# Four attention layers on one core: the eight-head layers as one unrolled series with an order per engine, the one-head layers as one series

### What does this kernel compute?

```python
def layer_0(x, adj, ...):                      # heads of 32 features
    nx = _ln(x, ln1_g, ln1_b)
    q, k, v = (split_heads(nx @ w + b) for w, b in ((wq, bq), (wk, bk), (wv, bv)))
    bias = jnp.where(adj > 0, 0.1 * adj * adj, -jnp.inf)[:, None]
    attn = softmax(einsum('bhqd,bhkd->bhqk', q, k) / sqrt(32) + bias)
    x1 = x + (merge_heads(einsum('bhqk,bhkd->bhqd', attn, v)) @ wo + bo)
    return x1 + gelu(_ln(x1, ln2_g, ln2_b) @ w1 + b1) @ w2 + b2

def layer_1_and_2(x, adj, ...):                # one head of 256 features
    sc = where(adj == 0, -inf, einsum('bld,bmd->blm', x @ Wq, x @ Wk) / 16)
    return layer_norm(x + einsum('blm,bmd->bld', softmax(sc), x @ Wv) @ Wo + bo, gamma, beta)

def layer_3(x, adj, ...):                      # heads of 32 features
    scores = where(adj == 0, -inf, einsum('bnhd,bmhd->bhnm', q, k) / sqrt(32))
    h = merge_heads(einsum('bhnm,bmhd->bnhd', softmax(scores), v)) @ Wo + bo
    return layer_norm(h + x, gamma, beta)
```

### Which lines change?

The eight-head layers lose the first block, the loop and the common steps. Each becomes one unrolled series over 8 graphs by units of four items, in which each engine has an order of its own, written out below. The output rows of a graph are spread over 16 units (one every second unit), so they run into the next graph's; in the last graph there is one to a unit. The two parts of a tile's heads stand side by side, so that three pairs of instructions of 128x128 (scaling and low part on DVE, high part on ACT) become one of 128x256 each; the edge bias takes one POOL instruction less; the ring of transposed items has 5 slots in place of 6, the ring of input rows 6 in place of 3. The two one-head layers become one series of 16 rounds with the weights of both loaded together; the rows of layer 2 are loaded once those of layer 1 are stored.

```diff
--- before.py
+++ after.py
...
+HALF = TILES // 2
+UNITS = GROUPS * TILES
+LAST = BATCH * UNITS
 RING = 3
-TURN_LAG = 2
-VALUE_LAG = 6
-HEADS_LAG = VALUE_LAG + 2
-P_SLOTS = 6
+P_SLOTS = 5
 VALUE_TILES = BANK // DIM
 VALUE_UNITS = TILES // VALUE_TILES
-LATE = 16
-EARLY = TILES // 2
 MOVES = 3 * GROUP
-INPUT_RING = 3
+INPUT_RING = 6
+HEADS_RING = TILES + 1
 BLOCKS = [("k", 0), ("k", 1), ("q", 0), ("q", 1)]
-SIDE = {step: ("block", n) for n, step in enumerate((1, 5, 9, 13))}
-TURN_STEP = 17
-SIDE |= {TURN_STEP + 2 * t: ("turn", t) for t in range(TILES)}
-SIDE |= {GROUP_ITEMS + step: ("block", 4 + n) for n, step in enumerate((1, 3, 9, 13))}
-SIDE |= {GROUP_ITEMS + step: ("value", n) for n, step in enumerate((5, 17, 21, 25))}
-FACTOR_STEP = GROUP_ITEMS + VALUE_LAG + 2
-SIDE |= {FACTOR_STEP + 4 * t: ("factor", t) for t in range(TILES)}
-SIDE |= {FACTOR_STEP + 3 + 4 * t: ("output", t) for t in range(TILES)}
-def on_act(n):
-    return n % 2 == 0 or n % 4 == 3
+FIRST_UNIT = HALF - UNITS
+OUTPUT_LAG = TILES + HALF
+def first_work(unit):
+    g, u = divmod(unit, UNITS)
+    if u < HALF:
+        return ("block", TILES * g + HALF + u) if 0 <= g < BATCH else None
+    if not 0 <= g + 1 < BATCH:
+        return None
+    if u < 2 * HALF:
+        return "turn", TILES * (g + 1) + 2 * (u - HALF)
+    if u < 3 * HALF:
+        return "block", TILES * (g + 1) + u - 2 * HALF
+    return "value", VALUE_UNITS * (g + 1) + u - 3 * HALF
+def second_work(unit):
+    work = first_work(unit)
+    return ("turn", work[1] + 1) if work and work[0] == "turn" else None
+def output_tile(unit):
+    for g in range(BATCH):
+        t, rest = divmod(unit - UNITS * g - OUTPUT_LAG, 1 if g == BATCH - 1 else 2)
+        if rest == 0 and 0 <= t < TILES:
+            return TILES * g + t
+    return None
+def penalty_tile(unit):
+    if unit < HALF:
+        if unit == FIRST_UNIT + 2:
+            return 0
+        return unit + HALF if 0 < unit + HALF < TILES else None
+    g, t = divmod(unit - TILES - 1, UNITS)
+    return TILES * (g + 1) + t if t < TILES and g + 1 < BATCH else None
+def on_act(half):
+    return half % TILES not in (1, 3)
...
-        heads_0, heads_1 = m.sb("heads_0", [P, TILES, P]), m.sb("heads_1", [P, 2, P])
+        heads = m.sb("heads", [P, HEADS_RING, GROUPS, P])
...
+        items = BATCH * ITEMS
+        tiles = BATCH * TILES
+        passes = range(FIRST_UNIT - 2, LAST + HALF + 4)
...
+        ahead = TILES + HALF + VALUE_UNITS
+        ahead_banks = [side, *turned]
...
+                        nc.gpsimd.tensor_scalar(edge[:], adj, 0.1 ** 0.5, 0.0, ALU.mult, ALU.add).then_inc(s_value, 1)
+                        pool.wait_ge(s_value, n + 1)
+                        nc.gpsimd.tensor_tensor(edge[:], edge[:], edge[:], ALU.mult).then_inc(s_squared, 1)
+                        pool.wait_ge(s_squared, n + 1)
+                        pool.wait_ge(s_mask, n + 1)
+                        nc.gpsimd.tensor_tensor(penalty[:, t, :], penalty[:, t, :], edge[:],
+                                                ALU.subtract).then_inc(s_penalty, 1)
...
-                            nc.gpsimd.tensor_scalar(edge[:], adj, 1.0, 0.0, ALU.mult, ALU.add).then_inc(s_value, 1)
-                            pool.wait_ge(s_value, n + 1)
-                            nc.gpsimd.tensor_tensor(edge[:], edge[:], edge[:], ALU.mult).then_inc(s_squared, 1)
-                            pool.wait_ge(s_squared, n + 1)
-                            nc.gpsimd.tensor_scalar(edge[:], edge[:], -0.1, 0.0, ALU.mult, ALU.add).then_inc(s_edge, 1)
-                            pool.wait_ge(s_edge, n + 1)
-                            pool.wait_ge(s_mask, n + 1)
-                            nc.gpsimd.tensor_tensor(penalty[:, t, :], penalty[:, t, :], edge[:],
-                                                    ALU.add).then_inc(s_penalty, 1)
...
+                for p in passes:
+                    half, item = 2 * GROUP * p, GROUP * p
+                    turn(half)
+                    turn(half + 1)
+                    weigh(p - 1)
+                    side_work(second_work(p))
+                    turn(half + 2)
+                    turn(half + 3)
+                    score(item + 4)
+                    factor(output_tile(p + 1))
+                    turn(half + 4)
+                    turn(half + 5)
+                    score(item + 5)
+                    output(output_tile(p))
+                    score(item + 6)
+                    turn(half + 6)
+                    turn(half + 7)
+                    side_work(first_work(p + 1))
+                    score(item + 7)
...
+                    nc.vector.tensor_tensor(pair, pair, side[:, 0:DIM], ALU.mult).then_inc(s_side_free, 1)
...
+                    nc.vector.tensor_tensor(heads_low[:], heads[:, n % HEADS_RING, :, :], heads_high[:].bitcast(F32),
+                                            ALU.subtract).then_inc(s_heads_low, 1)
...
+                for p in passes:
+                    half, item = 2 * GROUP * p, GROUP * p
+                    norm_input(first_work(p + 1))
+                    center_row(output_tile(p - 1))
+                    copy_half(dve, nc.vector.tensor_copy, half + 1, s_copied_dve)
+                    least(item + 3)
+                    low_heads(output_tile(p))
+                    measure_input(first_work(p + 2))
+                    finish(second_work(p))
+                    copy_half(dve, nc.vector.tensor_copy, half + 3, s_copied_dve)
+                    invert(output_tile(p + 2))
+                    least(item + 4)
+                    scale_heads(output_tile(p + 1))
+                    least(item + 5)
+                    add_output(output_tile(p))
+                    measure_input(second_work(p + 2))
+                    scale_row(output_tile(p - 1))
+                    norm_input(second_work(p + 1))
+                    measure_row(output_tile(p))
+                    least(item + 6)
+                    finish(first_work(p + 1))
...
+                    nc.scalar.copy(heads_high[:], heads[:, n % HEADS_RING, :, :]).then_inc(s_heads_high, 1)
...
+                for p in passes:
+                    half, item = 2 * GROUP * p, GROUP * p
+                    keep_heads(p - 2)
+                    copy_half(act, nc.scalar.copy, half - 6, s_copied_act)
+                    exponential(item - 1)
+                    copy_half(act, nc.scalar.copy, half - 4, s_copied_act)
+                    copy_half(act, nc.scalar.copy, half - 3, s_copied_act)
+                    exponential(item)
+                    high_heads(output_tile(p))
+                    copy_half(act, nc.scalar.copy, half - 2, s_copied_act)
+                    copy_half(act, nc.scalar.copy, half - 1, s_copied_act)
+                    round_side(first_work(p))
+                    exponential(item + 1)
+                    copy_half(act, nc.scalar.copy, half, s_copied_act)
+                    exponential(item + 2)
+                    round_side(second_work(p))
+                    make_mask(penalty_tile(p - 1))
         m.clear()
-        with nc.Fori(0, BATCH // SPAN) as span:
-            iteration([span * SPAN + g for g in range(SPAN)], (span * SPAN + SPAN) % BATCH, True)
-            m.clear()
...
-def single_head_layer(nc, tag, x_dram, adj_dram, ident_dram, w, out_dram):
+def single_head_layers(nc, tag, drams, adj_dram, ident_dram, packs):
+    LAYERS = len(packs)
+    ROUNDS = LAYERS * BATCH
...
-        def iteration(graphs, b_next, attend):
-            prepared = [*graphs[1:], b_next] if attend else [b_next]
-            items = SPAN * TILES if attend else 0
+        def iteration(attend):
+            prepared = list(range(1, ROUNDS)) if attend else [0]
+            items = ROUNDS * TILES if attend else 0
...
+                            layer, b = divmod(prepared[h], BATCH)
+                            if layer:
+                                for slot in s_out:
+                                    sp.wait_ge(slot, 16 * TILES * (prepared[h] - BATCH + 1) // len(s_out))
+                            sp.dma_start(x_in[:], view(drams[layer], b)).then_inc(s_x, 16)
                         if not attend:
...
-        iteration(None, 0, False)
+        iteration(False)
         m.clear()
-        with nc.Fori(0, BATCH // SPAN) as span:
-            iteration([span * SPAN + g for g in range(SPAN)], (span * SPAN + SPAN) % BATCH, True)
-            m.clear()
+        iteration(True)
+        m.clear()
...
-    single_head_layer(nc, "l1", after_0, adj, ident, packed("L1"), after_1)
-    single_head_layer(nc, "l2", after_1, adj, ident, packed("L2"), after_2)
+    single_head_layers(nc, "l1", [after_0, after_1, after_2], adj, ident, [packed("L1"), packed("L2")])
```

More of the change, by code:

```diff
@@ L400, in multi_head_layer @@
         s_x = [m.sem(f"x{i}") for i in range(INPUT_RING)]
-        s_adj = [m.sem(f"adj{i}") for i in range(EARLY)]
-        s_penalty, s_value, s_squared, s_edge, s_mask = (m.sem("penalty"), m.sem("value"), m.sem("squared"),
```

(71 more changed lines are left out.)

832 lines of the change are left out of this document (406 added, 426 removed).

### What does the profiler show before the change?

One profiled execution on the slowest core, in us unless ns is written; L12 is line 12 of the kernel. 1 busy time (PEld: TensorE's weight loads), 2 busy tenths in 40 slices (PEclk: granted clock), 3 DMA queues, 4 the chain that ended last, 5 costly groups with the idle time before them and its releaser, 6 DMA issues. The chain is left out here.

```text
span 4494.5 us, 104260 instructions
## 1 busy us (share of the span) xinstructions
PE 3986.1 (89%) x39376; PEld 3424.3 (76%) x39376; DVE 3201.1 (71%) x6654; ACT 2782.5 (62%) x5355; POOL 1667.8 (37%) x1372
## 2 busy tenths in 40 slices
PE   4899998999997798889899699896899998899998
PEld 3777776777776687778798698796677777677777
DVE  3888887788786576656566466564688788688787
ACT  3888887888886222233333233332788887788887
POOL 4334333333332111156566466564132222132222
PEclk9999999999999899989999899998999999999999
DMA  3323323323323111122232232332332332333332
GB/s 104 81 69 97 83 69 90 86 73 95 81 69 85 43 40 40 54 97 92 89 97 92 83 96 82 97 99 81 99 101 81 87 86 67 91 89 88 79 88 62
DMA packets 202146, 368.44 MB, mean 82 GB/s; under 512 B 31136, under 2 KB 140576, under 8 KB 201632
## 3 DMA queue, kind: packets, MB, share of 16 engines
q1 hardware_dynamic: 201632, 361.56, 28.3%
HBM read 212.55 MB, written 41.94 MB: 57 GB/s over the span
## 5 line engine op out<-in xcount | busy, mean ns | idle before, releaser
L767 DVE CUSTOM_DVE_ANT_0 l_probs<-l_scores,l_penalty 128x1024 f32<-128x1024 f32 x1024 | 1248.4, 1220 | 411.5 <-PE l_scores L636 407.4
L867 ACT ACTIVATE l_probs<-l_probs,l_row_min 128x1024 f32<-128x1024 f32 x1024 | 1194.2, 1166 | 162.3 <-DVE l_row_min L767 157.0
L654 PE MATMUL l_turned<-l_ident,l_probs 128*128 128x128 f32 x8192 | 1111.7, 276 | 153.4 <-ACT l_probs_t L712 119.8
L654 PEld LDWEIGHTS l_turned<-l_ident,l_probs 128*128 128x128 f32 x8192 | 929.1, 141 | 403.8 <-ACT l_probs L867 159.2
L712 ACT COPY l_probs_t<-l_turned 128x512 f32<-128x512 f32 x1536 | 859.2, 593 | 233.2 <-PE l_turned L654 230.7
L636 PE MATMUL l_scores<-l_k_stack,l_q_stack 96*128 96x512 f32 x2048 | 714.5, 431 | 46.1 <-PEq L75 23.9
L1315 POOL TENSOR_SCALAR l_penalty<-l_adj 128x1024 f32<-128x1024 int32 x132 | 481.9, 3650 | 339.2 <-DVE l_row_min L1483 322.5
L619 PE MATMUL l_summed<-l_probs_t,l_values 128*32 128x128 f32 x16384 | 501.9, 275 | 3.7 <-ACT l_probs_t L712 3.7
L580 POOL TENSOR_SCALAR l_penalty<-l_penalty 128x1024 f32<-128x1024 int32 x68 | 248.6, 3656 | 690.8 <-DMA l_penalty<-adj 686.7
L619 PEld LDWEIGHTS l_summed<-l_probs_t,l_values 128*32 128x32 f32 x16384 | 433.0, 110 | 46.9 <-issue 42.2
L1444 ACT ACTIVATE l_probs<-l_probs,l_row_min 128x1024 f32<-128x1024 f32 x128 | 147.4, 1151 | 508.7 <-DVE l_row_min L1483 508.7
(11 more groups left out here) (215 smaller groups left out, 8169.6 us busy)
## 6 DMA issues: line engine op xcount, KB each, us to landing
l_penalty<-adj SPq DMA_DIRECT2D x136, 512.0 KB, 4.0
l_adj<-adj SPq DMA_DIRECT2D x132, 512.0 KB, 3.5
l_k_stack<-l_part_high SPq DMA_DIRECT2D x272, 128.0 KB, 2.4
l_q_stack<-l_part_high SPq DMA_DIRECT2D x256, 128.0 KB, 2.4
l_x_in<-after SPq DMA_DIRECT2D x18, 1024.0 KB, 6.9
l_k_stack<-l_part_low SPq DMA_DIRECT2D x136, 128.0 KB, 2.4
l_q_stack<-l_part_low SPq DMA_DIRECT2D x128, 128.0 KB, 2.4
after<-l_result SPq DMA_DIRECT2D x128, 128.0 KB, 3.4
```

Source lines behind the costliest of these rows:

```text
L654: op = nc.tensor.transpose(turned[n % 2][:, j * P:(j + 1) * P], probs[:, item % RING, k * P:(k + 1) * P], ident[:])
L767: nc.vector.tensor_tensor_reduce(out=probs[:, step % RING, :], in0=scores[step % 2][:], in1=penalty[:, tile, :], scale=1.0, scalar=3.0e38, ...
L867: nc.scalar.activation(probs[:, item % RING, :], probs[:, item % RING, :], ACT.Exp, bias=row_min[:, head:head + 1], scale=-1.0, accum_out= ...
```

### How fast was the old version?

| what | value |
| --- | --- |
| time, median of 3 runs | 4496.8 us (4495.0 to 4500.61) |
| the profiled execution's own time | 4496.16 us |
| its span | 4494.5 us, 104260 instructions |
| PE busy | 3986.1 us (89%) |
| DVE busy | 3201.1 us (71%) |
| ACT busy | 2782.5 us (62%) |
| POOL busy | 1667.8 us (37%) |
| L867, exponential of one item on ACT | 1166 ns, x1024 |
| L712, copy of half a transposed item on ACT / on DVE | 593 ns, x1536 / 683 ns, x512 |
| L767, penalty and row minimum of one item on DVE | 1220 ns, x1024 |

### What did the forecast say?

The prediction took TensorE to bound the kernel inside the passes, with ScalarE next; savings of 97 + 30 + 96 = 223 us off 4,497 us gave about 4,272 us, likeliest 4,270 us, range 4,195 to 4,365 us.

### Faster or slower?

Faster: a run takes 6.1% less time than it did.

The kernel takes 4221.4 us (median of 4 runs, 4220.5 to 4225.5) against 4495.9 us before on the same chip: a ratio of 0.9391 with a 95% interval from 0.9377 to 0.9405. The profiled execution spans 4218.6 us.

A forecast was written before the change was run, and what follows sets the result against it.

The forecast's parts named there:

- First term, the meetings: Loop turns of the eight-head and one-head layers and the passage between the one-head layers go: near 97 us saved.
- Second term, the useless preparation: At each layer's end graph 0 is no longer prepared again, and two first blocks lose their barriers: 30 us saved.
- Third term: Inside eight-head passes, order per engine, spread output rows and merged instructions win back about half TensorE's idle time: near 96 us.
- The way to the other side: Copies and minima wait behind side work, five slots bind, 1,024 items lose 0.15 us each: about 4,525 us; chance slower 0.04.

### Why was the prediction right, and by which terms it fell short?

The forecast was 4,270 us in a range of 4,195 to 4,365; measured were 4221.4 us. (Its terms of 97, 30 and 96 us, taken off 4,497, give 4,274 and not the 4,272 that it names.) The direction held, and so did the three sources of the gain; the gain was 275 us where 227 were forecast, because the first term was too small and because the third counted idle time alone.

**What bounds the kernel.** The prediction took TensorE as the bound of the eight-head layers, with ScalarE close behind. That held: inside a series TensorE went from 91% to 94% busy in layer 0 and from 94% to 97% in layer 3, where little idle time is left to win.

**First term, the meetings (97 us forecast).** It read about 12 and 16 us off the two eight-head loop turns, 12 us off each of the two one-head turns, and 45 us off the passage between the one-head layers. This is the step that was mis-sized most: it took TensorE's idle time in windows of 20 to 60 us, which end before the engines are in step again. Behind layer 0's window of 740 to 770 us the trace of the kernel before shows TensorE's busy time, with the count of its matmuls, first:

```profile
770.00:780.00 10.00, 8.67 (x57) 7.04 (x56) 7.17 (x12) 9.49 (x17) 4.37 (x4) 0.99 0.59 220
```

TensorE is busy there 8.67 of 10 us but starts only 57 matmuls, where 10 us of a pass have 110. The starts of the row minimum give 20.0 us for layer 0's turn (744.5 to 767.1, less one item of 2.6 us) and 23.5 us for layer 3's (3805.3 to 3831.3, less 2.5); the graph behind a turn is then some 3 us shorter than the next, so that the net price is rather 17 and 20 us. The one-head layers gave 97 us against 69: at the new rate of 8.13 us to an item, 64 items of a layer took 16.8 us too long before, and the passage from one layer to the next 63.7 us. Putting the one-head layers back alone took the kernel from 4221 to 4321.6 us, 100 us. The term measures about 141 us.

**Second term, the useless preparation (30 us forecast).** In the eight-head layers the last graph fell by 24.2 and 19.6 us where the others fell by 8.6 and 7.6; the rest, 15.6 and 12.0 us, is put down to the preparation. That is an estimate, as the last graph's output rows moved too. The start of the kernel gained 7.3 us. The term held, with 28 and 7 us against 30; the preparation of the one-head layers is inside their 97 us.

**Third term, half of TensorE's idle time inside the passes (96 us forecast).** Outside the loop turns the two layers got shorter by 77 and 74 us; less the 28 us of preparation that is about 123 us. The idle time itself was sized well: in these stretches it fell from 194.3 to 103.1 us, by 91 us. What the term left out is that TensorE's busy time would fall as well: from 2413.0 to 2353.1 us, some 32 us more than the preparation, for nearly the same matmuls. How much of that is the clock (mean 0.98 to 1.00 before, 0.99 after) and how much the modelled ends of matmuls behind fewer waits is open. Which waits would shrink was read rightly, transposes waiting for exponentials and copies, but not what lies behind them. In 600 us of layer 3 VectorE stood idle 89.7 us ahead of its row minima, 88.8 of them waiting for scores that TensorE made too late in the common step; now it is 5.0 us in 580. The prediction also named the order, the spread output rows and the merged instructions together and priced none by itself. With the merged instructions split again the kernel took 4230.9 us, 9.5 us more, which the intervals don't separate. With the output rows bunched again it took 4362.0 us, 141 us more, in the main because the factor of one tile (the inverse row sums, turned by TensorE) and the output product of another then need the same bank of PSUM, the memory that matmuls write, in the same unit: TensorE waited 113 us for it in the two layers, 4 us in the changed kernel, and in layer 0 its clock was lower too. With the engines back in common steps it took 4447.8 us, 226 us more. Each undoes more than the whole 123 us. So both the order and the spread rows are needed; the split between them stays open, also because the common steps that were put back are not those of the kernel before (their graphs took 169 to 175 us, its own 161 to 166). What the smaller ring of transposed items, the larger one of input rows and the GpSimd instruction saved did by themselves was not tested.

**What was left out.** The longer tails, which gave back 12.3 us ahead of the one-head layers and 9.6 us at the end. Ahead of the one-head layers it is mostly that both layers' weights are loaded and split at once: with those layers as before the stretch took 527.2 us and not 537.0. At the end more output rows come behind the last item: 30 matmuls of their product follow the last row minimum, 18 before.

**The way to the other side** was an order in which copies and minima wait behind side work and the five slots of transposed items bind, at 4,525 us. The slots did not bind: the trace shows no copy of the changed kernel waiting for one to come free. That a wrong order costs more than the change gains is so, though the change avoids it, and not behind side work but behind one another: with TensorE's scores made one item later, all else as in the changed kernel, it took 4924.8 us, for the minimum waited for its scores, VectorE's copy for the minimum and the transposes for the copy. A longer lag without a new order is no way either: the kernel before with three items of lag in place of two took 4684.0 us, as with a ring of three exponentials a minimum then waits for a transpose (131 us in 600 of layer 3).

**The main cause.** Two causes of like size made the 275 us. Running 8 and 16 graphs in one series, without a loop turn or a passage between layers, gave about 141 us. A matched order on all engines, with the output rows spread, shortened a graph from 166 to about 157.5 us in layer 0 and from 161.4 to 153.8 in layer 3, about 123 us in all. Preparing no graph that nobody uses gave an estimated 28 us more in the eight-head layers; start, passage and tails took back 16 us net. Of the 141 us the one-head part was tested by putting it back (100 us); the turns of the eight-head layers and the 28 us are read from the traces alone.

### What carries over to other kernels?

When several engines share rings of two or three buffers, write down for each engine what its next instruction waits for, and look at the engine that frees the buffers, not only at the one that bounds the kernel: an instruction that waits delays all that stand behind it, and making the scores one item later cost 703 us here. Don't let two users of a single bank fall into one unit of work; give one of them every second unit. Price a loop turn by the start times of one repeated instruction on both sides of it, not by the idle time in a window around it. And compare busy time together with the count of instructions: the same matmuls were busy 58 us longer in one layer of the kernel with bunched output rows.

### What did the runs show of the hardware?

Waits cost TensorE twice. In the run with the output rows bunched it waited 1.87 us ahead of an output at 623.2 us, and these windows of 2 us (busy time of TensorE, its weight loads, VectorE, ScalarE and GpSimd, then the granted clock) show what followed:

```profile
620.00:622.00 2.00, 1.36 (x10) 0.92 (x8) 2.00 (x2) 1.78 (x4) 2.00 (x2) 1.00 0.97 215
622.00:624.00 2.00, 0.77 (x3) 0.77 (x4) 2.00 (x4) 1.12 (x2) 0.28 (x1) 0.73 0.97 209
624.00:626.00 2.00, 2.00 (x10) 1.70 (x9) 0.74 (x3) 0.53 (x3) 0.00 (x0) 0.50 0.48 105
```

The clock fell to 0.50, that is 1.2 in place of 2.4 GHz, after 4 us with 2.13 us of work, and 128x256 matmuls of the output took 0.41 us, where the median after the change is 0.28. In layer 0 the clock's mean was 0.95 in that run and 0.99 after the change, and TensorE was busy 58 us longer for the same matmuls. In layer 3 of that run the same wait lasted at most 1.0 us, and the mean was 0.99. The Trainium skill, "TensorE: Matmul & The Clock Gate", section "HAM oscillation — how this bites in real kernels", describes a matmul kernel whose clock falls behind every wait for a DMA, of some 3 to 5 us. This trace agrees that waits bring the clock down; here they were waits for an engine, and the longest ahead of this fall was 1.87 us.

A small copy on VectorE took up to eight times as long while GpSimd ran a certain instruction. The copy of the inverse sums has a median of 295 ns in layer 0 after the change, and of 1270 ns with bunched rows; later units brought the median back. The line's durations are the least, the median and the most, for the changed kernel, the bunched rows, and the bunched rows in later units:

```profile
L849 DVE COPY l_inverse<-l_row_sum x64: 293/295/2069, 181.2 to 1336.6; 128x256 f32<-128x256 f32 x64
```

```profile
L849 DVE COPY l_inverse<-l_row_sum x64: 293/1270/2485, 183.2 to 1455.0; 128x256 f32<-128x256 f32 x64
```

```profile
L849 DVE COPY l_inverse<-l_row_sum x64: 293/295/2066, 220.5 to 1408.5; 128x256 f32<-128x256 f32 x64
```

Of the 64 copies 21, 53 and 29 took over 0.6 us, and all but one of these 103 ran beside GpSimd's `tensor_tensor` that subtracts the edge bias (128x1024, 2.4 us; 7 and 3 copies beside it stayed short in the first two kernels). Layer 3 has no such instruction, and there 28 of the 32 copies beside GpSimd's 3.7 us `tensor_scalar` stayed short with bunched rows. The row minimum, which reads its scores from PSUM, took at most 1.23 us in layer 0 of all three kernels, also beside GpSimd. The slow copy stands ahead of VectorE's reading of the bank that TensorE waits for, which is a likely reason why that wait is longer in layer 0 (up to 1.9 us) than in layer 3 (up to 1.0); no run tested it alone. The Trainium skill, "GPSIMD Engine Reference", section "1. Specifications", says that GpSimd shares its SBUF interfaces with VectorE and contends with instructions of two SBUF inputs or in a two-port mode; that these copies run in such a mode is not shown by the trace, the slowdown beside GpSimd is.
